# The output product of an attention layer moved between the two transposes of its pair

**Trace summary.** The page is one execution under the profiler, slowest core; times in us unless marked ns, Lnnn a source line. Parts: engine busy times, 40 slices in busy tenths (PEclk is TensorE's granted clock), DMA queues, the critical chain, the costliest instruction groups (busy, mean ns, idle before and its releaser), DMA issues.

```text
span 1249.3 us, 30351 instructions
## 1 busy us (share of the span) xinstructions
PE 1183.5 (95%) x10706; PEld 1010.1 (81%) x10706; DVE 917.1 (73%) x2607; ACT 780.9 (63%) x1764; POOL 339.6 (27%) x906
## 2 busy tenths in 40 slices
PE   6789999999999999999999999999999999999876
PEld 5668888888888888888888888888888888888754
DVE  3547778687877868777777777868787786877766
ACT  3146667666666666657666666766766666665765
POOL 3203132141322314232231413224132231412121
PEclk9899999999999999999999999999999999999989
DMA  5092936729095591928539093662919458190850
GB/s 181 14 154 70 158 88 100 151 44 190 27 146 109 72 179 30 160 71 132 119 63 188 18 166 80 112 139 47 187 30 148 105 75 176 32 147 32 121 83 18
DMA packets 91589, 130.02 MB, mean 104 GB/s; under 512 B 7336, under 2 KB 42288, under 8 KB 91440
## 3 DMA queue, kind: packets, MB, share of 16 engines
q1 hardware_dynamic: 91440, 128.09, 57.4%
HBM read 44.18 MB, written 8.39 MB: 42 GB/s over the span
## 4 chain that ended last, share of the span: by engine, by line
PE 78%; DVE 11%; issue 3%; DMA 3%; POOL 2%; ACT 1%; SPq 1%; DVEq 0%; POOLq 0%; ACTq 0%
PE job L381 39%; PE turn L504 13%; PE ctx_ps L529 9%; PE score L488 7%; PE ctx_ps L554 5%; DVE masked L708 3%; PE job L427 2%; DVE stats L866 2%; PE ctx_ps L540 2%; DVE y L858 1%; DMA out<-out_sb 1%; DVE hids_l L831 1%; DMA q_stack<-q_l 1%; PE job L460 1%; ACT hid L621 1%
## 5 line engine op out<-in xcount | busy, mean ns | idle before, releaser
L606 ACT ACTIVATE probs<-masked,shift 128x512 f32<-128x512 f32 x512 | 366.3, 717 | 124.9 <-POOL shift L943 124.9
L708 DVE CUSTOM_DVE_ANT_0 masked<-score,mask 128x512 f32<-128x512 f32 x512 | 330.5, 683 | 112.3 <-PE score L488 111.0
L943 POOL TENSOR_SCALAR shift<-rowmax 128x1 f32<-128x1 f32 x512 | 108.8, 213 | 725.4 <-DVE rowmax L708 724.1
L504 PE MATMUL turn<-ident,probs 128*128 128x128 f32 x2048 | 271.3, 274 | 12.2 <-DVE probsT L721 7.7
L504 PEld LDWEIGHTS turn<-ident,probs 128*128 128x128 f32 x2048 | 234.0, 141 | 41.9 <-ACT probs L606 13.3
L592 ACT ACTIVATE probsT<-turn 128x512 f32<-128x512 f32 x384 | 226.7, 590 | 43.8 <-PE turn L504 43.8
L488 PE MATMUL score<-k_stack,q_stack 128*128 128x512 f32 x512 | 188.6, 443 | 23.2 <-DVE rowmax L708 16.5
L631 ACT ACTIVATE prod_h<-job 128x512 fp32r<-128x512 f32 x96 | 57.5, 598 | 144.8 <-PE job L381 144.8
L529 PE MATMUL ctx_ps<-probsT,v_use 128*32 128x128 f32 x4096 | 139.2, 277 | 1.0 <-DVE probsT L721 1.0
L529 PEld LDWEIGHTS ctx_ps<-probsT,v_use 128*32 128x32 f32 x4096 | 104.6, 110 | 22.8 <-issue 21.5
L488 PEld LDWEIGHTS score<-k_stack,q_stack 128*128 128x128 f32 x512 | 83.1, 199 | 38.9 <-DVE rowmax L708 29.2
(11 more groups left out here) (102 smaller groups left out, 2381.6 us busy)
## 6 DMA issues: line engine op xcount, KB each, us to landing
adj_in<-in_adj SPq DMA_DIRECT2D x16, 1024.0 KB, 8.1
mask<-in_adj SPq DMA_DIRECT2D x64, 256.0 KB, 11.7
k_stack<-k_h SPq DMA_DIRECT2D x64, 256.0 KB, 5.7
k_stack<-k_l SPq DMA_DIRECT2D x64, 256.0 KB, 8.5
q_stack<-q_h SPq DMA_DIRECT2D x64, 256.0 KB, 11.9
q_stack<-q_l SPq DMA_DIRECT2D x64, 256.0 KB, 12.7
x_in<-in_x SPq DMA_DIRECT2D x16, 512.0 KB, 9.7
v_use<-v_new SPq DMA_DIRECT2D x32, 256.0 KB, 9.4
```

Of the source, the lines that this page charges most:

```text
L504: last = pe.transpose(turn_ps[k % 2][:, c * P:(c + 1) * P], probs[:, k % 4, c * P:(c + 1) * P], ident[:])
L606: act.activation(probs[:, k % 4, :], masked[:, k % MASKED, :], ACT.Exp, bias=shift[:, h:h + 1], scale=SCORE_SCALE, accum_out=rowsum[:, ste ...
L708: dve.tensor_tensor_reduce(masked[:, i % MASKED, :], score_ps[i % 2][:], mask[:, t, :], 1.0, float(np.finfo(np.float32).min), ALU.mult, AL ...
L943: pool.tensor_scalar(shift[:, h:h + 1], rowmax[:, h:h + 1], -SCORE_SCALE, None, ALU.mult).then_inc(shift_ready, 1)
```

**Old kernel.**

- median of 3 runs: 1250.05 us (1249.41 to 1250.31)
- profiled execution, its own time: 1251.08 us
- span of its profile: 1249.3 us
- TensorE matmuls busy: 1183.5 us (95%)
- TensorE weight loads busy: 1010.1 us (81%)
- VectorE busy: 917.1 us (73%)
- ScalarE busy: 780.9 us (63%)
- GpSimd busy: 339.6 us (27%)
- mean granted TensorE clock: 0.991
- share of TensorE in the chain that ended last: 78%

**Reference program.**

```python
def _L1_gnn_ref(x, adj_matrix, bond_matrix, Wq, bq, Wk, bk, Wv, bv, Wo, bo, seq_len):
    ...
    q, k, v = (proj(Wq, bq), proj(Wk, bk), proj(Wv, bv))
    scores = jnp.einsum('bhqd,bhkd->bhqk', q, k) * SCALE
    mask = (adj_matrix + bond_matrix)[:, None, :, :]
    scores = scores * mask
    attn = jax.nn.softmax(scores, axis=-1)
    ctx = jnp.einsum('bhqk,bhkd->bhqd', attn, v)
    ctx = ctx.transpose(0, 2, 1, 3).reshape(b, seq_len, EMBED_DIM)
    return jnp.einsum('bse,fe->bsf', ctx, Wo) + bo
...
x = _layernorm(x + _L0_gnn_ref(x, adj, ...), axis=-1)
x = _layernorm(x + _L1_gnn_ref(x, adj, adj, ...), axis=-1)
```

**Change tried.** On TensorE the output product is issued behind the transposes of the first head of its pair, instead of behind the context, and it also waits until the previous residual addition has read the columns that it writes. The context keeps its own wait for the same count.

```diff
                 if not exists(graph) or g != GROUPS - 1:
                     return
                 pe.wait_ge(ctx_ready, due(graph, STEPS, step + 1))
+
+                if (n := due(graph, NT, t)) is not None:
+                    pe.wait_ge(y2_ready, n)
                 if b == 0:
                     pe.wait_ge(w_ready, 3 * FC + 1)
                 for e in range(FC):
...
                             if r == turn_pair:
                                 turn_weights(n, w)
                     turn(b, first)
+                    out_product(b, second)
                     turn(b, second)
                     context(b, second)
-                    out_product(b, second)
                     turn_reciprocals(b, second)
                     scores(b, first)
                     scores(b, second)
```

**After the run.** Change in run time: -0.27%.

| | before | after |
|---|---|---|
| median | 1250.05 us (7 runs, 1248.84 to 1251.82) | 1245.97 us (7 runs, 1244.48 to 1247.62) |
| ratio to before, 95% interval | | 0.9973, 0.9963 to 0.9982 |
| profiled execution, its own time | 1251.08 us | 1246.61 us |
| span of its profile | 1249.3 us | 1244.8 us |
| TensorE matmuls busy | 1183.5 us | 1180.6 us |

A forecast was written before the change was run, and what follows sets the result against it. The prediction took TensorE to bound the kernel where the change acts. Its terms, -1.3 us in the pairs, -0.7 us in the drain and -0.3 us in the last graph, summed to -2.3 us: 1247.8 us, within 1244.5 to 1251.5 us.

The forecast's parts named there:

- TensorE bounds the kernel: Where the change acts, TensorE was taken as 95% busy, with no wait in middle pairs holding an output product.
- The added wait is free: In 64 pairs, the product's wait for the residual addition should cost nothing; earlier transposes already wait for a later VectorE copy.
- The 0.20 us gap behind the context: On the weight loads after the context, 0.20 us idle should move from the product to the reciprocals, not vanish.
- The saving in the middle: In each of 64 pairs, 0.02 us less, within 0.05 either way, as reciprocals no longer queue behind the product: -1.3 us.
- ScalarE's later second copy: In pairs with a product, ScalarE gets the second transposes up to 0.9 us later; its idle time should shield TensorE.
- In the drain the product fills the wait ahead of the context: At the end, the product runs in TensorE's 1.01 us wait; some 0.9 us earlier, of which VectorE passes on about 0.7.
- The last graph: In the final graph, where second transposes start behind a small gap, the move may give 0.3 us.
- The way to a slower kernel: In 64 pairs, exposed 190 ns load and late ScalarE copies cost 0.08 us each, giving 1254.2 us; slower had chance 0.12.

**Why the prediction was right, and where its sum was off.**

A pair is the work of two attention slots: transposes of probabilities, every second time the context and the transpose of the softmax's reciprocals, in four pairs of a graph the output product, then two score matmuls, and behind them mostly matmuls of other jobs. The drain is what is left to run behind the last graph.

The main cause: the kernel gained 4.1 us (1250.05 to 1245.97 us). Matched matmul by matmul, the two traces put 2.9 us of it in the pairs of the running graphs and 0.9 us in the drain. In the pairs, the product no longer is the first matmul behind the context. The context runs in column tiles of 32 columns. Behind it TensorE's weight loads stand idle for 0.20 us, and the first matmul on the whole array then shows a part of its own weight load: the product's first took 483 ns instead of 379 ns (load 190 ns), the reciprocals in its place take 328 ns instead of 272 ns (load 138 ns). The exchange, 104 for 55 ns, is 0.049 us, and 0.041 us of it are left at the end of the pair (3.520 to 3.479 us). The place of the product behind the context is the cause; that was shown by three kinds of change. With the product ahead of the context but behind both transposes, or behind the reciprocals, the pair was as short (3.479 and 3.475 us). With the scores (load 186 to 190 ns) first behind the context in place of the reciprocals, pairs were 0.043 us longer with a product and 0.048 us without one, where no wait for another engine covered it. With a context on the whole array, so that no tile change was left, the two orders took 3.201 us each. That it is the length of the load that sets the price is argued from sizes: the loads of product and reciprocals differ by 52 ns and their prices by 49 ns, and the scores pay about as much more. No run changed the length of a load alone.

Point by point:

- *TensorE bounds the kernel, with no wait in the middle pairs that hold a product.* Right in three of the four such pairs of a graph; in the fourth TensorE stands 0.13 us ahead of the first transposes, for a VectorE copy, before and after. The gain arrives in the time as it stands in the pair, 0.045 us for each of 58 products.
- *The added wait is free, because the first transposes already wait for a VectorE copy that is issued behind what it waits for.* Right: with the added wait in every product, but the old order except in the drain, the lag against the kernel before changed by 0.02 us over the 58 products of the middle.
- *The 0.20 us gap behind the context changes its owner and does not vanish.* Right: ahead of the reciprocals it was found 44 times (8.7 us) in the middle before, and 86 times (17.1 us) after. The Trainium skill, TensorEngine Tiling (Array Packing), section Key Properties, says that a change of the tiling mode drains the engine. The trace agrees: 0.17 and 0.20 us of idle weight loads on the two sides of the context, and none with a context on the whole array.
- *The saving in the middle: 0.02 us a pair, 1.3 us in all.* This term of the sum was mis-sized. It is 0.041 to 0.045 us a pair, and 2.6 us over the 58 products of the middle, where 0.02 us would have given 1.2 us. The prediction had the gap's owner change at no price, and took the 0.02 us from the reciprocals that no longer queue behind the product; no row gave that figure. The price depends on the owner, and the trace of before held it: the product's matmuls read 379 ns at the median and 483 ns at most, the reciprocals 272 and 328 ns, so either costs more behind the context, and the difference, 0.05 us, could be read off.
- *ScalarE's later second copy does not reach TensorE.* Right: its waits for transposes were 43.8 us before and 43.9 us after.
- *In the drain the product fills the wait ahead of the context, and VectorE passes on 0.7 us of it.* The first half is right, the second is not: 0.87 us arrived. VectorE held back next to nothing. Its copy of the turned reciprocals starts at 1237.45 us, when its output ends (1237.05 + 0.41 us), but also only 0.03 us behind the end of the reciprocals' own transpose (1237.09 + 0.33 us), as it does where VectorE is idle. With the change in the drain alone these 0.87 us were all that moved with an edited instruction.
- *The last graph, where the product fills a small gap ahead of the second transposes, gives 0.3 us.* Right in kind, and 0.20 us in size, nearly all of it in one pair (0.19 us). With the product ahead of the context but behind both transposes that pair gained 0.04 us, so 0.15 us came from the place between the transposes.
- *The way to a slower kernel: the product's 190 ns load is not hidden behind a transpose.* It was hidden. Between the transposes no matmul of the product was longer than 382 ns, so the load behind transposes costs 3 ns at most; it was behind the context that it showed.

The forecast was 2.3 us of gain (1247.8 us) and the measured one is 4.1 us by the medians, 3.4 us by the ratio; 3.8 us were found in moved work in the traces, which is 1.5 us above the forecast. The term of the middle is nearly all of that. The forecast had gains above 0.2% (0.42) a little less likely than a time within 0.2% (0.46), and it was the small term of the middle that made it so. Single runs cannot confirm the split: the kernel before ran from 1248.84 to 1251.82 us, a spread as wide as the largest of these terms, and with the change in the drain alone the kernel took 1247.30 us, 1.3 us and not 2.9 us above the whole change. The split rests on one trace of each kernel, and on the steadiness of the pairs in it.

**What to carry to other kernels.**

Where matmuls in small tiles stand between matmuls on the whole array, look at what stands first behind them. Here the weight loads stood idle on both sides of the narrow context in every order that was tried, but what the way back cost depended on the first matmul there. Try the matmul with the shortest weight load in that place, and the long ones behind one that can cover their load. Keep an eye on what each move makes wait: with the reciprocals moved ahead of the context, TensorE waited for VectorE, and the kernel took 1260.34 us. Read shortest, median and longest time of one line, not the mean: a matmul that is 104 ns longer once in four times names its own neighbour. And look at the drain and the pairs in which a stage is missing separately: 0.9 of 3.8 us came from a single one of them.

**What the runs showed of the hardware.**

The two changes of tile size are dear beside what is saved on them. The context of 16 narrow tiles, with the same probabilities as moving operand, made a pair 2.609 - 2.338 = 0.27 us longer than one of 4 full-width matmuls, and the whole kernel 32.5 us slower (1249.85 against 1217.40 us). By the starts of matmuls only 0.03 us of the 0.27 us lie between the first and the last matmul of the context (0.81 against 0.78 us). The context starts 0.20 us instead of 0.11 us behind the last transpose, the reciprocals 0.20 us instead of 0.11 us behind the last matmul of the context, and the scores 0.08 us instead of 0.03 us behind the reciprocals. The full-width one leaves out three quarters of the products, so this is no saving to be had, only the size of what the tiling costs here.

The start of a matmul in the record says little of what it hands on. With the product behind the reciprocals the scores start 0.11 us earlier than with the change (2.82 against 2.93 us behind the first transpose), yet the job matmul behind them is only 0.004 us earlier. The Trainium skill, TensorE: Matmul & The Clock Gate, section Step-by-step: what each phase is for, says that weight loads are pulled ahead of running matmuls while the matmuls stay in order. The trace agrees where no tile change stands between: in the change, the product's first load starts at 683.72 us, 0.11 us ahead of its first matmul (683.83 us); behind the context in the kernel before, load and matmul both start at 687.04 us.
